# Adding up the last batch's expert blocks on TensorE with one-hot weight matrices, in new instruction orders

**Profiler page.** One profiled execution on the slowest core, in us unless ns is written; L12 is line 12 of the kernel. 1 busy time (PEld: TensorE's weight loads), 2 busy tenths in 40 slices (PEclk: granted clock), 3 DMA queues, 4 the chain that ended last, 5 costly groups with the idle time before them and its releaser, 6 DMA issues.

```text
span 663.2 us, 15589 instructions
## 1 busy us (share of the span) xinstructions
PE 577.7 (87%) x5166; PEld 431.2 (65%) x5166; DVE 411.2 (62%) x1135; ACT 401.9 (61%) x723; POOL 328.5 (50%) x441
## 2 busy tenths in 40 slices
...
GB/s 176 34 247 214 153 283 263 191 17 22 45 18 13 21 26 9 17 33 18 17 248 49 180 260 274 195 253 217 222 254 283 88 176 231 288 286 273 278 164 59
DMA packets 64734, 100.99 MB, mean 152 GB/s; under 512 B 9276, under 2 KB 50016, under 8 KB 64224
## 3 DMA queue, kind: packets, MB, share of 16 engines
...
...
## 4 chain that ended last, share of the span: by engine, by line
PE 58%; DVE 19%; issue 9%; ACT 6%; DMA 3%; POOL 3%; SPq 1%; POOLq 0%; DVEq 0%; ACTq 0%
PE banks L1386 10%; PE banks L1394 10%; DVE negmax L1001 10%; PE banks L1307 9%; PE banks L1289 6%; PE banks L1277 6%; PE banks L1228 6%; PE banks L1369 4%; PE banks L1364 3%; ACT probs L867 3%; PE banks L1279 2%; ACT hblk L905 2%; DMA xblk<-xs 1%; DMA got<-ys,from_row 1%; POOL xn L697 1%
## 5 line engine op out<-in xcount | busy, mean ns | idle before, releaser
L1001 DVE TENSOR_REDUCE negmax<-banks 128x2 f32<-128x768 f32 (+3 forms) x192 | 193.1, 1040 | 46.9 <-PE banks L1279 46.2
L867 ACT ACTIVATE probs<-banks 128x1024 f32<-128x1024 f32 (+2 forms) x192 | 157.2, 894 | 36.9 <-PE banks L1289 36.4
L905 ACT ACTIVATE hblk<-banks,wcur 128x128 f32<-128x128 f32 x340 | 95.3, 374 | 79.9 <-PE banks L1386 79.6
L743 POOL TENSOR_SCALAR_AFFINE_SELECT probs<-probs 128x512 f32<-128x512 f32 x128 | 79.5, 636 | 129.3 <-ACT probs L867 128.4
L1277 PE MATMUL banks<-kpad,qst 128*128 128x256 bf16 (+3 forms) x512 | 116.2, 302 | 13.7 <-issue 7.6
L767 POOL DMA_INDIRECT xs<-x2n,row x64 | 63.0, 984 | 100.0 <-DVE row L1085 72.1
L1386 PE MATMUL banks<-xblkT,wcur 128*128 128x128 f32 x680 | 94.3, 283 | 15.4 <-issue 9.2
L1386 PEld LDWEIGHTS banks<-xblkT,wcur 128*128 128x128 f32 x680 | 84.2, 195 | 24.2 <-issue 13.8
L1289 PE MATMUL banks<-qmst,kpad 128*128 128x512 bf16 (+3 forms) x512 | 93.3, 305 | 5.5 <-DVE negmax L1001 2.2
L1279 PE MATMUL banks<-future,identb 128*128 128x128 bf16 x512 | 95.9, 220 | 0.0
L1394 PE MATMUL banks<-wcur,hblk 128*128 128x128 f32 x680 | 92.6, 282 | 3.2 <-ACT hblk L905 2.6
...
...
## 6 DMA issues: line engine op xcount, KB each, us to landing
...
```

The source lines that it names most:

```text
L743: pool.affine_select(out=v, in_=v, compare_op=ALU.is_ge, fill=0.0, base=0, pattern=[[0, R], [1, P]], channel_multiplier=-1).then_inc(maske ...
L867: nc.scalar.activation(probs[:, g % 2, heads[0]:heads[-1] + 1, PCOL[tiles]:PCOL[tiles] + P * tiles], unit_view(PLACE["E", b, n], tiles), A ...
L905: ins = nc.scalar.activation(hblk[:, k % 3, q, :], one(PLACE["HB", g, s])[:, P * q:P * q + P], ACT.Gelu_apprx_tanh, bias=wcur[:, k % NW, 2 ...
L1001: dve.tensor_reduce(negmax[:, g, tiles - 1, heads[0]:heads[-1] + 1], unit_view(PLACE["M", b, n], tiles), AX.X, ALU.max, negate=True).then_ ...
```

**Old kernel.**

| | before |
|---|---|
| time, median of 3 (us) | 667.15 |
| the profiled execution's own time (us) | 664.9 |
| its span (us) | 663.2 |
| TensorE busy, share of the span | 577.7 us, 87% |
| VectorE busy | 411.2 us, 62% |
| ScalarE busy | 401.9 us, 61% |
| GpSimd busy | 328.5 us, 50% |
| bytes moved by the DMA queues | 100.99 MB, mean 152 GB/s |
| chain that ended last, by engine | PE 58%, DVE 19%, issue 9%, ACT 6%, DMA 3%, POOL 3% |

**Task.**

```python
# x: (8, 512, 128); everything is float32
x = x + attention(layernorm(x))          # 16 heads, causal, score width 3, value width 8
xf = layernorm(x)
shared = gelu(xf @ Wfc_s + bfc_s) @ Wproj_s + bproj_s      # 128 -> 512 -> 128
topk_p, topk_i = top_k(softmax(xf @ Wr), 2)                # 8 experts
topk_p = topk_p / sum(topk_p)
gate[token, topk_i] += topk_p
for e in range(8):
    h = gelu(xf @ Wfc[e] + bfc[e]) @ Wproj[e] + bproj[e]
    routed = routed + h * gate[:, e:e + 1]
x = x + shared + routed
```

**Change tried.** The blocks of the last group are no longer stored, nor are batch 7's rows gathered. When the places of batch 7's rows are known (SL, now kept as floats), VectorE builds four sets of diagonal matrices (DG), two of places and two of gate weights, and TensorE multiplies them by a matrix of ones (RB), which gives every partition the places and weights of all 512 tokens; ScalarE copies them to SBUF (RE). For each of the 15 blocks VectorE makes two matrices of 128x512 (SB) that hold the token's weight where the place is that row of the block, else zero, and TensorE multiplies them with the block's result in eight float32 products that accumulate over all the blocks in one bank (CM). VectorE adds that bank to batch 7's output in two halves. The buffers lie in those of attention that batch 7 has done with. One small constant more is made at the start. The five lists of steps are all new; the line of words that came with them says that only the sending of rows (SC) is held apart in them. TensorE's first block (XT.0.0) stood behind E.6.10 and M.6.23 of batch 6 in the old list and stands behind E.5.21 of batch 5 in the new one. The old and the new list of TensorE are cut here to their ends.

```diff
@@ the end of TENSOR_ORDER @@
-    XT.1.10@7 HB.1.18@5 HB.1.19@6 HB.1.20@7 XT.1.11@5 YB.1.18@6 HB.1.21@7 YB.1.19@6 HB.1.22@5 XT.2.0@6
-    YB.1.20@7 XT.2.1@6 HB.2.0@5 YB.1.21@7 YB.1.22@6 HB.2.1@6 HB.2.2@7 YB.2.0@6 XT.2.2@5 YB.2.1@6 HB.2.3@6
-    XT.2.3@7 HB.2.4@7 YB.2.2@6 YB.2.3@6 HB.2.5@7 XT.2.4@6 HB.2.6@5 YB.2.4@6 HB.2.7@7 YB.2.5@6 XT.2.5@5
-    HB.2.8@4 YB.2.6@7 YB.2.7@7 HB.2.9@6 XT.2.6@7 YB.2.8@6 YB.2.9@6 HB.2.10@7 HB.2.11@5 XT.2.7@6 YB.2.10@6
-    HB.2.12@7 YB.2.11@6 HB.2.13@5 YB.2.12@6 HB.2.14@7 YB.2.13@6 YB.2.14@7
...
+    Y.7.3@6 HB.1.14@7 HB.1.15@5 HB.1.16@6 XT.1.9@7 YB.1.14@5 HB.1.17@6 YB.1.15@5 XT.1.10@7 HB.1.18@4
+    YB.1.16@6 RB.7.2@7 HB.1.19@5 YB.1.17@6 XT.1.11@7 RB.7.3@4 YB.1.18@5 RB.7.1@6 YB.1.19@5 HB.1.20@6
+    RB.7.0@7 HB.1.21@5 YB.1.20@6 HB.1.22@7 YB.1.21@6 YB.1.22@7 XT.2.0@6 HB.2.0@6 HB.2.1@7 XT.2.1@5 YB.2.0@6
+    HB.2.2@7 YB.2.1@6 HB.2.3@5 XT.2.2@6 CM.2.0@7 CM.2.1@7 YB.2.2@6 HB.2.4@5 YB.2.3@6 HB.2.5@4 XT.2.3@6
+    CM.2.2@7 XT.2.4@6 YB.2.4@5 HB.2.6@4 YB.2.5@5 HB.2.7@6 CM.2.3@7 HB.2.8@5 YB.2.6@6 CM.2.4@7 HB.2.9@5
+    YB.2.7@6 XT.2.5@4 CM.2.5@7 XT.2.6@5 YB.2.8@4 HB.2.10@6 YB.2.9@4 HB.2.11@5 CM.2.6@7 XT.2.7@6 CM.2.7@7
+    YB.2.10@5 HB.2.12@6 CM.2.8@7 HB.2.13@4 YB.2.11@5 CM.2.9@7 HB.2.14@6 YB.2.12@5 CM.2.10@7 YB.2.13@5
+    CM.2.11@7 YB.2.14@6 CM.2.12@7 CM.2.13@7 CM.2.14@7
@@ the rest @@
-MORE = {"Y": NT, "YB": 2}
+
+LAST, LASTB = len(GROUPS) - 1, B - 1
+NSUM = 3
+
+
+MORE = {"Y": NT, "YB": 2, "CM": NBLK[LAST]}
...
-        ys = [dram(f"ys{g}", (NBLK[g] * P, C)) for g in range(len(GROUPS))]
+        ys = [dram(f"ys{g}", (NBLK[g] * P, C)) for g in range(LAST)]
...
+        block_row = sb("block_row", [P, NBLK[LAST]])
+        compact = sb("compact", [P, 2, NT])
+
+
+
+        spare = probs[:, 0].rearrange("p r w -> p (r w)")
+
+        onesf = xn[:, 0, :]
+        token_rows = spare[:, 0:4 * T].rearrange("p (n t) -> p n t", n=4)
+        diagonals = spare[:, 4 * T:8 * T].rearrange("p (n i c) -> p n i c", n=4, i=NT)
+        sums = spare[:, 4 * T:4 * T + 2 * NSUM * T].rearrange("p (n k t) -> p n k t", n=NSUM, k=2)
...
+            pool.iota(block_row[:], pattern=[[P, NBLK[LAST]]], base=0, channel_multiplier=1, allow_small_or_imprecise_dtypes=True)
...
+            def evacuate_rows(n):
+                act.wait_ge(spread_done, nth("RB", LASTB, n))
+                copy(token_rows[:, n, :], one(PLACE["RB", LASTB, n])).then_inc(token_rows_ready, 1)
...
+                if b == LASTB:
+                    dve.tensor_tensor(compact[:], row_f[:, b], from_f[:], ALU.subtract).then_inc(from_ready, 1)
+                    return
 
                 if b >= 2:
                     for h in range(2):
                         dve.wait_ge(got_rows[h], 16 * NT * (b - 1))
                 dve.tensor_tensor(from_row[:, b % 2], row_f[:, b], from_f[:], ALU.subtract).then_inc(from_ready, 1)
+
+            def spread_diagonals():
+
+                dve.wait_ge(from_ready, nth("SL", LASTB))
+                dve.wait_ge(pv_done, nth("PV", LASTB, 2))
+                dve.wait_ge(xn_turned, nth("T1", LASTB))
+                dve.memset(onesf, 1.0)
+                eye = ident[:].unsqueeze(1).to_broadcast([P, NT, P])
+                for k in range(2):
+                    dve.tensor_tensor(diagonals[:, k], eye, bc(compact[:, k], P), ALU.mult)
+                for k in range(2):
+                    ins = dve.tensor_tensor(diagonals[:, 2 + k], eye, bc(wtop[:, LASTB, :, k], P), ALU.mult)
+                ins.then_inc(diag_ready, 1)
+
+            def make_sums(s):
+
+                dve.wait_ge(token_rows_ready, after("RE", LASTB, range(4)))
+                if s >= NSUM:
+                    dve.wait_ge(summed, nth("CM", LAST, s - NSUM))
+                for k in range(2):
+                    ins = dve.scalar_tensor_tensor(sums[:, s % NSUM, k, :], token_rows[:, k, :], block_row[:, s:s + 1],
+                                                   token_rows[:, 2 + k, :], ALU.is_equal, ALU.mult)
+                ins.then_inc(sums_ready, 1)
+
+            def combine_summed(h):
+                dve.wait_ge(summed, nth("CM", LAST, NBLK[LAST] - 1))
+                dve.wait_ge(acc_ready, nth("SA", LASTB))
+                at = slice(NT // 2 * h, NT // 2 * h + NT // 2)
+                dve.tensor_tensor(acc[:, LASTB, at], one(PLACE["CM", LAST, 0]).rearrange("p (i c) -> p i c", i=NT)[:, at],
+                                  acc[:, LASTB, at], ALU.add).then_inc(out_ready, 1)
...
-                    dve.wait_ge(y_stored[k % NY], 16 * (k // NY))
+                    pg, pp = pair_at(k - NY)
+                    if pg == LAST:
+                        dve.wait_ge(summed, after("CM", pg, range(2 * pp, 2 * pp + in_pair(pg, pp))))
+                    else:
+                        dve.wait_ge(y_stored[k % NY], 16 * (k // NY))
...
+            def spread_rows(n, place):
+
+                pe.wait_ge(diag_ready, 1)
+                for i in range(NT):
+                    ins = mm(one(place)[:, P * i:P * i + P], onesf, diagonals[:, n, i, :], start=True, stop=True)
+                ins.then_inc(spread_done, 1)
+
+            def add_up(g, s, place):
+                k = pairs_up_to(g, s // 2)
+                pe.wait_ge(sums_ready, nth("SB", g, s))
+                pe.wait_ge(yblk_ready, nth("YE", g, s // 2))
+                for i in range(NT):
+                    for k2 in range(2):
+                        ins = mm(one(place)[:, C * i:C * i + C], sums[:, s % NSUM, k2, P * i:P * i + P], yblk[:, k % NY, s % 2, :],
+                                 start=(s == 0 and i == 0 and k2 == 0), stop=(s == NBLK[g] - 1 and k2 == 1), skip_group_check=True)
+                ins.then_inc(summed, 1)
```

More of the change, by code:

```diff
@@ L65 @@
[L65 to L69, removed]
@@ new lines @@
+    M.0.8@0 E.0.17@5 M.0.18@2 TP.0.0@6 M.0.19@4 E.0.12@0 M.0.22@2 M.0.20@4 E.0.13@0 M.0.21@2 M.0.6@4
+    E.0.16@0 M.1.0@2 E.0.14@4 E.0.15@0 TQ.1.1@5 TK.2.0@4 M.1.1@0 TM.0.1@6 PV.0.2@5 E.0.6@2 E.0.7@0 E.0.10@4
+    TP.0.2@6 E.0.8@2 E.0.11@7 M.1.4@0 E.0.9@4 TM.0.3@6 M.1.2@2 M.1.3@0 M.1.6@4 M.1.7@2 TQ.2.0@6 M.1.10@0
+    PV.0.1@7 TM.1.0@6 E.0.19@4 E.0.18@2 E.0.22@0 TP.0.1@6 E.0.20@4 M.1.17@7 E.0.21@2 M.1.23@6 M.1.8@0
+    E.0.23@7 M.1.9@4 E.1.5@6 M.1.12@2 E.1.0@0 TK.2.1@6 PV.0.3@7 TM.1.1@6 E.1.2@4 E.1.1@0 TP.0.3@6 E.1.4@2
@@ new lines @@
+    E.1.3@4 M.2.5@6 TO.0.0@7 M.1.13@0 M.1.16@2 M.1.14@4 PJ.0.0@6 PV.1.0@7 M.1.15@0 M.1.18@2 TP.1.0@6
+    M.1.19@4 M.1.22@0 E.1.11@7 E.1.10@2 TQ.2.1@6 QKV.3.0@7 M.1.21@2 TM.1.2@5 T2.0.0@4 M.2.11@6 E.1.6@0
+    RL.0.0@5 H.0.0@4 H.0.1@6 H.0.3@5 M.1.20@2 H.0.2@7 E.1.9@0 E.1.13@4 E.1.17@6 Y.0.0@7 Y.0.1@7 E.1.16@2
+    Y.0.2@7 RK.0.0@6 Y.0.3@7 E.1.14@0 E.1.15@4 M.2.3@2 QKV.3.1@6 E.1.8@0 E.1.7@4 E.1.12@2 TM.1.3@7 M.2.0@0
+    T1.4.0@6 M.2.1@4 M.2.4@2 M.2.6@0 PV.1.2@6 M.2.2@4 PV.1.1@7 TP.1.2@6 E.1.18@0 E.1.19@2 E.1.22@4 TP.1.1@7
@@ new lines @@
+    RK.1.0@6 Y.1.1@7 E.2.16@0 Y.1.2@7 E.2.15@2 Y.1.3@7 E.2.17@6 TP.2.1@5 M.2.21@0 M.3.6@2 M.3.7@4 TK.4.1@6
+    M.3.10@0 PV.2.2@7 TM.2.3@6 M.3.8@2 M.3.9@4 E.2.18@0 E.2.23@6 TP.2.2@7 E.2.19@2 E.2.22@0 E.2.20@4
+    M.3.17@6 M.3.23@7 M.3.1@2 E.2.21@4 TQ.4.0@6 TM.3.1@7 M.3.0@0 M.3.4@4 M.3.2@2 PV.2.3@6 M.3.3@0 E.3.6@4
+    TP.2.3@6 E.3.7@2 E.3.10@0 TO.2.0@6 E.3.8@4 M.3.12@2 TM.3.0@6 PJ.2.0@7 E.3.9@0 E.3.11@5 M.3.13@2 E.3.5@6
+    M.3.16@0 E.3.2@4 TQ.4.1@6 PV.3.1@7 M.3.15@4 E.3.0@2 TP.3.1@6 E.3.1@0 E.3.4@4 E.3.3@2 T2.2.0@6 M.3.18@0
@@ new lines @@
+    E.4.4@0 M.4.12@2 M.4.13@4 PJ.3.0@7 E.4.2@0 E.4.3@2 TM.4.1@6 M.4.16@4 M.4.14@0 E.4.7@2 E.4.11@6 TK.5.0@7
+    E.4.6@2 M.4.15@4 PV.4.0@7 TM.4.2@6 E.4.10@0 T2.3.0@7 E.4.8@2 E.4.9@4 TP.4.0@6 M.4.19@0 RL.3.0@7 H.3.2@6
+    H.3.0@7 H.3.3@5 PV.4.1@4 RK.3.0@6 H.3.1@7 M.4.22@2 M.4.20@0 Y.3.0@6 M.4.21@4 Y.3.1@6 M.4.18@2 Y.3.2@6
+    E.4.12@0 Y.3.3@6 E.4.13@4 TM.4.3@7 E.4.16@2 TP.4.1@6 E.4.15@0 M.5.5@7 E.4.17@6 TK.5.1@5 TQ.5.1@4
+    E.4.14@2 QKV.6.0@7 E.4.18@0 E.4.23@6 M.5.0@2 M.5.11@4 E.4.19@0 E.4.22@2 PV.4.2@6 E.4.20@4 E.4.21@2
@@ new lines @@
+    M.5.1@0 TP.4.2@6 M.5.4@4 M.5.2@2 QKV.6.1@7 PV.4.3@6 M.5.3@0 M.5.7@2 TP.4.3@6 M.5.6@4 M.5.10@0 T1.7.0@7
+    TO.4.0@6 TK.6.0@7 M.5.8@2 PJ.4.0@6 TM.5.0@7 M.5.9@0 TK.6.1@5 TQ.6.0@4 TQ.6.1@6 E.5.5@7 QKV.7.0@5
+    M.5.17@4 E.5.0@2 M.5.23@7 E.5.1@0 QKV.7.1@6 E.5.4@2 TM.5.1@4 E.5.2@0 M.6.11@7 E.5.11@4 E.5.3@2 E.5.10@0
+    T2.4.0@5 M.6.5@7 E.5.6@2 RL.4.0@5 H.4.3@7 H.4.2@5 H.4.1@4 E.5.7@0 H.4.0@7 E.5.8@2 RK.4.0@5 CT.0.0@4
+    PV.5.0@6 E.5.9@0 M.5.12@2 Y.4.0@7 TP.5.0@6 Y.4.1@7 M.5.13@4 Y.4.2@7 M.5.16@0 Y.4.3@7 M.5.14@2 M.5.15@4
@@ new lines @@
+    PV.5.1@6 TK.7.1@7 M.5.18@0 TP.5.1@6 TM.5.2@5 M.5.19@2 M.6.17@7 TK.7.0@4 M.5.22@0 M.5.20@2 E.5.12@4
+    E.5.17@6 E.5.13@0 E.5.16@2 M.5.21@4 M.6.23@6 E.5.14@0 E.5.15@4 M.6.7@2 TM.5.3@7 M.6.10@0 M.6.8@4
+    E.5.23@6 E.5.18@2 TQ.7.0@6 E.5.22@0 E.5.19@2 PV.5.2@7 E.5.20@4 E.5.21@2 XT.0.0@6 TP.5.2@7 XT.0.1@5
+    HB.0.0@6 M.6.9@0 HB.0.1@7 PV.5.3@5 YB.0.0@6 TP.5.3@7 YB.0.1@6 HB.0.2@7 TO.5.0@6 HB.0.3@5 XT.0.2@7
+    M.6.6@2 PJ.5.0@6 YB.0.2@7 HB.0.4@5 YB.0.3@7 XT.0.3@6 HB.0.5@4 M.6.0@0 HB.0.6@6 YB.0.4@7 XT.0.4@5
@@ new lines @@
```

(82 more changed lines are left out.)

242 lines of the change are left out of this document (77 added, 165 removed).

**Forecast.** The last group was taken as not quite TensorE's (busy 32.3 of 41.2 us, DMA share 0.79), then 22.0 us without TensorE. Tail against added sums gave +0.7 us, new lists 2 to 3 us off: 665.0 us, range 655 to 674.

**Outcome.** Run time went up by 0.9%.

The change made the kernel slower by 0.9%: 671.16 us, the median of 11 runs (667.47 to 672.68), against 665.57 us for the kernel before in 11 runs (660.57 to 668.23). The ratio is 1.009, with a 95% interval of 1.0063 to 1.0117. The time lies inside the forecast range of 655 to 674 us; the direction was forecast wrongly.

A forecast was written before the change was run, and what follows sets the result against it.

The forecast's parts named there:

- The tail shrinks by about 15.6 us: After the last block's products: store, gathers, weighted sums and output store, 22.0 us, shrink to 6.4 us, a gain of 15.6.
- The sums fill the idle time of the last group, and the exchange is a draw, +0.7 us: Last group's stretch: 25.2 us of added sums fill 8.9 us idle, growing it 16.3 us; against the tail's gain, +0.7 us.
- VectorE's matrices for the sums fit beside its work: Last group: two matrices per block at about 0.7 us each, 21 us, fit on VectorE beside 11.3 us busy.
- Spreading the rows (3.6 us of TensorE) hides in the idle time of the group before: Group before the last: 32 TensorE instructions, 3.6 us, go where 5.3 us of 40 were idle.
- The new lists take 2 to 3 us off: All engines' step orders, laid out for more TensorE work, less DMA and blocks earlier against attention: 2 to 3 us less.
- The rival that the prediction named for a slower kernel: Last group: sums wait in TensorE's fixed order, half the old idle time stays, about 672 us; chance of slower 0.38.

**Why the prediction was wrong.**

The main cause of the outcome is the new order of the lists, through VectorE's waits for gathered rows. The changed kernel took 671.16 us against 665.57 us before (ratio 1.009); for the new order 2 to 3 us less had been forecast. With VectorE's weighted sums of batches 0 to 6 freed from their gathers, all gathers and all other work kept, it took 664.21 us (ratio 0.9989, 0.9965 to 1.0013). The same edit in the kernel before changed nothing that can be measured (664.65 us, 0.9989, 0.9963 to 1.0014). So the waits cost the new lists about 7 us and the old ones nothing. The edit frees two things at once: the steps behind each sum in VectorE's list, and the next gathers, which need the sum's buffer; which of them carries the 7 us was not separated. It is the medians that show this; the one execution of the freed kernel whose trace was taken was its slowest (669.49 us) and does not show where the time went.

Point by point:

- **The tail shrinks by about 15.6 us: the mechanism was right.** What follows the last block's matmul fell from 22.0 us to 8.7, of which 5.4 us are sums of three blocks and not of one. With three sums in the tail the forecast's own terms give 12.0 us less (22.0 less 6.4 and 3.6); the trace shows 13.3.
- **The sums fill the idle time of the last group, and the exchange is a draw, +0.7 us: right, the number partly by luck.** TensorE's idle time in the last group's stretch fell from 9.9 us to 1.3. The forecast had no term for the clock: with fewer waits it went from 0.92 to 1.00, and the stretch came out some 3.8 us shorter than the added work would make it, which set off about what spreading the rows adds. From the end of the second group to the end of the kernel it took 61.2 us instead of 65.4. With the old lists kept and the sum joined to them well, the kernel took 665.44 us against 664.28 (ratio 1.001, 0.9982 to 1.0039).
- **VectorE's matrices for the sums fit beside its work: right.** VectorE was busy for 27.6 us of the 52.5 us of the last group's blocks.
- **Spreading the rows (3.6 us of TensorE) hides in the idle time of the group before: not settled.** With the new sum on the old lists, leaving the spreading out gave ratio 1.0042 instead of 1.0065, 1.5 us less (3.0 by the medians), with overlapping intervals. With the new lists the second group ended at about 605 us with the spreading and at about 606 us in the kernel without it and with the old tail.
- **The new lists take 2 to 3 us off: this is the step that failed.** It was argued from their intent (more TensorE work, less DMA, blocks earlier), and no row of the profile priced it. With the old tail put back under the new lists the kernel took 674.22 us, 9.9 us more than before. Both lists of VectorE place the weighted sums between the steps on which TensorE depends: the evacuation of a block's result and the copy of its transpose. The new one places those of batches 2 to 4 earlier among them: batch 3's first half stood behind the evacuation of the second group's ninth pair of blocks and stands behind that of its third, and runs at 558.7 us instead of 588.2, batch 4's at 572.9 instead of 608.2. VectorE takes its list in order, so a sum whose rows have not landed holds up the steps behind it, and the next gathers too. Between 490 and 641 us VectorE waited for gathers for 20.9 us in 8 places instead of 9.7 us in 3, and TensorE's idle time between 500 and 560 us grew from 3.1 to 11.0 us.
- **The rival that the prediction named for a slower kernel was the wrong one.** It said that the new sums would wait in TensorE's order and leave half of the last group's idle time, 672 us. The time was close to that, but the idle time there was nearly all filled; the loss came 45 to 105 us ahead of that group, from 500 to 560 us, in a stretch for which the forecast had no term.

The trace of the kernel before could have warned: VectorE waits 5.3 us there for the gathers of batch 1's first half, up to 535.9 us, though off the chain that ended last. The gathers take long. GpSimd's timeline in the changed kernel has one every 1.25 us at best (0.94 busy and 0.30 of issue), eight for a batch, and the chain shows the last of a half land late:

```profile
536.97 4.62 DMA got<-ys,from_row
...
552.44 5.85 DMA got<-ys,from_row
```

GpSimd's bar of 0.94 us is not the transfer: the rows are usable 4.6 and 5.9 us after the issue began. The Trainium skill, Perfetto Trace Analysis, section "DMA Instruction — SWDGE (GPSIMD)", says that such a bar ends when the descriptors are made and not when the data has moved; the trace agrees, with these two numbers beside 0.94.

Two things stay open. Moving only two of the waiting sums behind the block steps gave 670.63 us (ratio 1.0106, 1.0069 to 1.0144), no gain that can be measured, though it removed TensorE's two longest waits and took its idle time between 500 and 560 us from 11.0 to 7.4 us. VectorE still waited 15.5 us for gathers, instead of 20.9. So the cost is not in those two places alone; which of the others carry it was not separated, nor was the delay of TensorE's steps from the delay of the next gathers. And the attempt to find the losing half of the lists by crossing old and new halves (ratios 1.0172 and 1.021) told nothing: both came out as slow as the whole new lists with the old tail (1.0162) or slower, and carry waits that come from the joints, 7.2 us in one.
